# Later sending of two stacks of attention operands in a gated cross-attention and expert block

**Trace summary.** One profiled execution on the slowest core, in us unless ns is written; L12 is line 12 of the kernel. 1 busy time (PEld: TensorE's weight loads), 2 busy tenths in 40 slices (PEclk: granted clock), 3 DMA queues, 4 the chain that ended last, 5 costly groups with the idle time before them and its releaser, 6 DMA issues.

```text
span 1072.5 us, 11874 instructions
## 1 busy us (share of the span) xinstructions
PE 941.9 (88%) x3889; PEld 530.1 (49%) x3889; DVE 648.9 (61%) x1281; ACT 415.8 (39%) x789; POOL 113.7 (11%) x96
## 2 busy tenths in 40 slices
PE   5894779999999869999899978999999995999957
PEld 2443345545566425544656534554655643555425
DVE  4756468883834658884562747887472555888221
ACT  2010227765221216766221214767322121777521
POOL 6013000000221200000220300000022300000000
PEclk9987969999999979999999987999999996999969
DMA  9000567712200394841120084870220047581020
GB/s 289 17 0 1 82 76 77 86 40 79 79 1 1 51 126 47 86 71 33 49 79 1 20 109 55 85 110 2 79 79 1 0 74 104 56 85 22 2 79 20
DMA packets 32038, 63.01 MB, mean 59 GB/s; under 512 B 4542, under 2 KB 23780, under 8 KB 28388
## 3 DMA queue, kind: packets, MB, share of 16 engines
q1 hardware_dynamic: 29600, 57.44, 32.0%
q10 hardware_dynamic: 2180, 4.73, 3.1%
q0 software_dynamic: 192, 0.01, 0.0%
HBM read 25.99 MB, written 2.10 MB: 26 GB/s over the span
## 4 chain that ended last, share of the span: by engine, by line
PE 53%; issue 26%; DMA 7%; DVE 6%; POOL 4%; ACT 3%; SPq 2%; POOLq 0%; DVEq 0%; ACTq 0%
PE PS L1022 23%; PE PS L1172 9%; PE PS L1209 8%; PE PS L1185 8%; DMA KS<-k_parts 3%; DMA QS<-max_rows 2%; POOL rstd L475 2%; PE PS L1281 1%; SPq L362 1%; DVE nat L754 1%; DMA WO<-in_L_xattn_wo 1%; PE PS L1262 1%; DVE stats L733 1%; ACT PROB L663 1%; PE PS L1065 1%
## 5 line engine op out<-in xcount | busy, mean ns | idle before, releaser
L905 DVE TENSOR_REDUCE neg_max<-PS 128x1 f32<-128x512 f32 x512 | 324.3, 682 | 97.6 <-PE PS L1172 93.9
L663 ACT ACTIVATE PROB<-PS 128x512 f32<-128x512 f32 x512 | 271.1, 601 | 144.8 <-PE PS L1185 143.7
L1172 PE MATMUL PS<-KS,QS 96*128 96x512 f32 x384 | 178.6, 488 | 45.1 <-DMA KS<-k_parts 27.5
L1185 PE MATMUL PS<-QS,KS 98*128 98x512 f32 x384 | 157.5, 417 | 0.8 <-ACT PROB L663 0.8
L1172 PEld LDWEIGHTS PS<-KS,QS 96*128 96x128 f32 x384 | 79.1, 209 | 138.0 <-DVE neg_max L905 68.9
L1209 PE MATMUL PS<-PROB,V 128*17 128x512 f32 x1024 | 133.9, 598 | 4.3 <-DMA QS<-max_rows 4.3
L475 POOL TENSOR_TENSOR rstd<-var_eps,minus_half 128x2 f32<-128x2 f32 (+1 forms) x40 | 33.5, 838 | 722.9 <-DVE var_eps L743 722.9
L1185 PEld LDWEIGHTS PS<-QS,KS 98*128 98x128 f32 x384 | 76.1, 200 | 20.7 <-ACT PROB L663 8.8
L557 ACT ACTIVATE geluT<-PS 128x512 f32<-128x512 f32 x32 | 19.1, 597 | 129.4 <-PE PS L1022 129.4
L1022 PE MATMUL PS<-W,hT 128*128 128x256 f32 x256 | 56.2, 381 | 3.7 <-DVE hT L855 3.7
L1022 PE MATMUL PS<-actT,W 128*128 128x512 f32 x128 | 58.2, 615 | 1.1 <-ACT actT L594 1.1
(11 more groups left out here) (155 smaller groups left out, 1181.8 us busy)
## 6 DMA issues: line engine op xcount, KB each, us to landing
W<-in_L_xattn_w SPq DMA_DIRECT2D x8, 1024.0 KB, 7.7
KS<-k_parts SPq DMA_DIRECT2D x32, 256.0 KB, 8.4
QS<-q_hi SPq DMA_DIRECT2D x16, 256.0 KB, 4.6
QS<-q_lo SPq DMA_DIRECT2D x16, 256.0 KB, 8.6
KS_lent<-k_parts SPq DMA_DIRECT2D x16, 256.0 KB, 8.4
x_in<-in_x SPq DMA_DIRECT2D x4, 512.0 KB, 3.5
emb<-in_ctx SPq DMA_DIRECT2D x4, 512.0 KB, 7.9
KS<-k_parts SPq DMA_DIRECT2D x16, 128.0 KB, 5.0
```

What stands on the lines that cost most here:

```text
L663: act.activation(PROB[:, blk % 2, s % NJ, half, :], PS[:, SCORE_BANK + u % SCORE_BANKS, :], ACT.Exp, scale=KD ** -0.5).then_inc(exped.sem, 1)
L905: nc.vector.tensor_reduce(neg_max[:, g % 2, c:c + 1], PS[:, n % MAX_BANKS, :], AX.X, ALU.max, negate=True).then_inc(max_red.sem, 1)
L1172: pe.matmul(PS[:, n % MAX_BANKS, :], QS[slot][0:ROW_MAX, j, t * P:(t + 1) * P], KS[slot][0:ROW_MAX, j, :], start=True, stop=True).then_inc ...
L1185: pe.matmul(PS[:, SCORE_BANK + u % SCORE_BANKS, :], KS[slot][0:ROWS, j, st * P:(st + 1) * P], QS[slot][0:ROWS, j, :], start=True, stop=Tru ...
```

**Timings so far.**

| | before |
|---|---|
| time, median of 3 (us) | 1071.91 (1070.05 to 1072.92) |
| profiled execution: time, span (us) | 1074.27, 1072.5 |
| mean granted TensorE clock | 0.943 |
| TensorE matmul busy | 941.9 us, 88% |
| VectorE busy | 648.9 us, 61% |
| ScalarE busy | 415.8 us, 39% |
| GpSimd busy | 113.7 us, 11% |
| DMA moved | 63.01 MB, mean 59 GB/s |
| chain that ended last | PE 53%, issue 26%, DMA 7%, DVE 6%, POOL 4%, ACT 3%, SPq 2% |

**Computes.**

```python
n1 = _ln(x, ln1_g, ln1_b)
mha_probs = softmax(mean(n1, axis=1) @ mha_rw + mha_rb)
q  = einsum('btd,mdhk->mbhtk', n1, mha_wq) + mha_bq
kk = einsum('btd,mdhk->mbhtk', n1, mha_wk) + mha_bk
v  = einsum('btd,mdhk->mbhtk', n1, mha_wv) + mha_bv
attn = softmax(einsum('mbhtk,mbhsk->mbhts', q, kk) / sqrt(KD), axis=-1)
ctx  = einsum('mbhts,mbhsk->mbthk', attn, v)
x = x + einsum('mbtd,bm->btd', einsum('mbthk,mhkd->mbtd', ctx, mha_wo) + mha_bo, mha_probs)
```

**Modification.** The sync engine waits for the count of round 0's second half before it issues the stacks of rounds 2 and 3. ScalarE waits for the same count before it issues round 1's stack, and copies value tiles 0 and 1 ahead of that wait instead of behind the issues.

```diff
@@ sync engine, stack_rounds
                     sp.wait_ge(qk_hi.sem, qk_hi.at(b, 2 * tiles.stop))
                     stack_round(sp, 0, tiles, done)
+                sp.wait_ge(stacked_early[1].sem, stacked_early[1].at(b, 4 * 16))
+                sp.sem_inc(wait_carrier, 1)
                 for r in range(2, RING):
                     stack_round(sp, r, slice(0, NJ), stacked[r])
@@ ScalarE, batch_row
                 for n in range(2 * NJ):
                     high_part(n)
+                for t in range(2):
+                    copy_values(t)
                 act.wait_ge(qk_hi.sem, qk_hi.at(b, 2 * NJ))
                 act.wait_ge(qk_lo.sem, qk_lo.at(b, 2 * NJ))
+                act.wait_ge(stacked_early[1].sem, stacked_early[1].at(b, 4 * 16))
                 stack_round(act, 1, slice(0, NJ), stacked[1])
-                for t in range(NT):
+                for t in range(2, NT):
                     copy_values(t)
```

**Forecast.** The prediction took copies within the chip, not TensorE, to bound the kernel where the change acts. A gain of 2.3 to 2.5 us in each of four batches, some 9 us in all, gave 1063 us, likely between 1055 and 1073.

**Effect.**

| | before | after |
|---|---|---|
| time, median (us) | 1071.99 | 1081.72 (1081.31 to 1081.96) |
| profiled execution: time, span (us) | 1074.27, 1072.5 | 1081.96, 1080.2 |
| mean granted TensorE clock | 0.943 | 0.938 |
| chain that ended last: DMA, PE, ACTq | 7%, 53%, 0% | 8%, 49%, 3% |

The account below looks back on a forecast made before the run.

Parts of the forecast that it names:

- the second half of round 0's stack would land in about 7.0 us and TensorE's wait for it vanish: Batch 0, round 0: sent alone, the second half lands near 129.6, about 4.9 us earlier, against TensorE's 5.08 us stop.
- round 1's stack would start at 129.6, as soon as round 0's second half was there: ScalarE's queue, batch 0: round 1's stack starts at 129.6 instead of 122.6, once the second half has landed.
- round 1's stack would take 12.8 us and land near 142.5: Batch 0: sharing the engines with round 2's, round 1's stack takes 12.8 us as before and lands near 142.5.
- the last two value tiles would follow near 137, off the path: ScalarE, batch 0: the last two value tile copies follow its issues near 137 and are off the path.
- the shift at round 1's maxima would carry to the end one for one: Chain's end at round 1's maxima moves from 145.0 to 142.5: 2.3 to 2.5 us for each of four batches.
- The way to the other side that was named: Three stacks pushed together: round 1's lands after 17 us, TensorE at half clock, 2 us lost per batch; slower: chance 0.13.

**Why the prediction was wrong.**

The forecast was 1063 us; measured were 1081.72, ratio 1.0093 (1.0075 to 1.011).

- **That the second half of round 0's stack would land in about 7.0 us and TensorE's wait for it vanish: right.** It took 6.9 us (123.24 to 130.14), and the 5.1 us stop is gone.
- **That round 1's stack would start at 129.6, as soon as round 0's second half was there: short by 1.5 us.** ScalarE copies two value tiles ahead of the issue, and the second one could start only at 131.59 in batch 0, when TensorE had made it. The first copy left at 131.67 instead of 130.14. This cost nothing that shows: in the two batches where the issue left 1.5 us sooner (6.9 us after round 0's maxima began, not 8.3 or 8.4), round 1's maxima began no sooner (27.3 and 27.5 us after, against 27.1 and 27.2).
- **That round 1's stack would take 12.8 us and land near 142.5: this is the step that failed.** It took 18.8 us and landed at 150.5. The 12.8 us were taken from the kernel before, on the ground that two queues shared the engines there as well. They were a little short even there, as the sum used 8.4 us for the last copy, the median of two copies, and that one took 9.2: 13.6 us in all. The larger error is the neighbour. In the kernel before the stack's 1.05 MB had 0.93 MB beside it; in the changed kernel rounds 2 and 3 brought 1.50 MB, where the forecast had counted round 2 alone, and the second part of it came at a lower rate (192 GB/s up to 142 us, then 122 and 107). With rounds 2 and 3 held until round 1 had landed, the same stack took 12.1 us; with round 3 alone held, 14.9, and 15.7 as the mean of four batches against 19.6. With round 3's stack read from the partitions of round 2's, and as many bytes, the mean was 17.5: so part of round 3's price is its bytes and part the partitions that it is read from.
- **That the last two value tiles would follow near 137, off the path: late, and still off it.** The four issues held ScalarE until 140.93, so the tiles were copied at 140.98 and TensorE transposed the maxima, which waits for them, at 142.21. Round 1's stack landed 8 us after that and set the time.
- **That the shift at round 1's maxima would carry to the end one for one: too simple.** Between them and the scores lies a 16 KB copy of the row maxima, on which TensorE waits. It took 5.1 us before, 3.2 in the changed kernel, where the bulk was nearly through, 7.5 and 7.7 in kernels where rounds 2 and 3 were streaming beside it, and 2.4 where nothing did. The sum had no term for it.
- **The way to the other side that was named** (the three stacks crowd, round 1's takes 17 us, TensorE falls to its lower clock, 1080 us) has the mechanism that was seen, with 18.8 us; the granted clock was 0.50 from 142.0 to 150.5. That its 1080 us came so near to 1081.7 is partly luck: round 1's maxima were 4.7 us later against round 0's, not 2, and the row maxima's copy then gave 1.9 us back. It was held to be the unlikely case, without a count of the bytes that would run beside round 1.

The main cause of the 9.7 us: with round 1's stack sent at 131.7 instead of 122.6, its copies run beside those of round 3, which are needed only two rounds later. They take 18.8 us and TensorE stops 7.9 us for them, in place of the 5.1 us stop that the change removes. With round 3's stack held until the first row maxima had landed, and nothing else altered, the changed kernel took 1065.6 us instead of 1081.7, ratio 0.9922 (0.9897 to 0.9947) to the kernel before, and the kernel before with the same hold 1064.2: with round 3 out of the way, no cost of the change shows. The two parts of the change were slower alone as well, each by one of two waits. With round 1's stack held on ScalarE and rounds 2 and 3 sent as before, the kernel took 1090.8 us (round 1's stack 22.1 us long in batch 0). With rounds 2 and 3 held on the sync engine and round 1's sent as before, it took 1081.5 us (row maxima 7.5 us on the way). Both holds together cost less than the sum of the two. As the issue times have it, round 3 is then further behind round 1 (its maxima start 27.1 us after round 0's, not 30.5), and the copy of the row maxima comes so late that the bulk is nearly done (3.2 us).

The kernel before had the same fault in small: with round 3's stack held there, and no other change, it took 1064.2 us, ratio 0.9923 (0.9891 to 0.9955), with its row maxima 2.4 us on the way and not 5.1. The wait for round 0's second half was real, and the change removes it, but the place of round 3's stack mattered more.

The Trainium skill, in "DMA: Bandwidth & Descriptors", section "Queues, rings and completion order", says that each DMA engine takes the queues that have work in turn, a packet at a time. By that rule a second queue with bulk takes turns with the first for as long as both have packets. The trace agrees in direction: 270 packets of the sync engine's queue moved beside 192 of ScalarE's, so not one for one, and round 1's stack took 18.8 us against 12.1 us alone.

What stays open: why round 1's copies took 22.1 us with round 1's stack alone held was read from the issue times of the other queue, not tested. The holds of round 3 were not tried at other places. Nor was it tried to let VectorE move the row maxima out of PSUM ahead of its first reductions for round 1: in the changed kernel they were transposed at 142.21 and their copy left only at 152.84, behind the wait for round 1's stack.

**What to carry to other kernels.**

When a copy is delayed, count what will run beside it at its new time, in bytes and by source, and not only what it leaves behind; a duration measured beside one neighbour says little beside another. Order the queues by when each piece is needed: the piece needed last is the one to hold, and here this alone was worth 0.8%. Look for small copies on the critical path behind the bulk, as they can cost more than the wait that is being removed.

**What the runs showed of the hardware.**

- A 16 KB copy within the chip took 2.4 us with nothing else in the queues and 7.5 to 7.7 us beside another queue's 256 KB copies, 0.72 to 0.77 MB in that time.
- What two queues move together depended on the partitions that they read. The sync engine's queue alone, copying out of 16 partitions, moved 108 GB/s (1.19 MB from 136 to 147 us in the kernel with its hold alone). Two queues that read partitions 16 to 31 and 32 to 47 moved 169 GB/s together over 10.4 us (210 and 164 in two windows of it); where 48 to 63 had taken the place of 32 to 47, two queues moved 122 and 107, with the DMA share full in both cases. Changing the source partitions of round 3's stack, with the same bytes, destinations and waits (and other scores as the result), moved the kernel from 1081.7 to 1074.4 us; some of that may be round 1's earlier issue in two batches.
- The Trainium skill, in "SBUF — State Buffer", section "Door 1: The DMA port swizzle", says that partitions 32 apart lie on the same DMA port, and gives about 27.2 GB/s for a port. By it partitions 16 to 31 and 48 to 63 use the same four ports, 32 to 47 four others, and four ports give an estimated 109 GB/s. The trace agrees with 107 and 108 GB/s; the 122 GB/s of one window, in which round 2's last copy was still under way, lie above it.
- ScalarE's issue of a 256 KB copy took 0.6 to 0.7 us on a free queue and mostly 2.3 to 4.3 us behind copies still under way; all four of round 1 held ScalarE for 9.3 us in the changed kernel (131.67 to 140.93), and the last two value tiles were copied only at 140.98.
